# Moving the stores of the expert results from ScalarE's queue to SyncE's

### Which function is being tuned?

```python
x = x + 0.5 * _L0_ffn_ref(_layernorm(x), ...)   # experts, top 2 of 8, and a shared one
x = x + _L0_attn_ref(_layernorm(x), ...)
x = x + 0.5 * _L0_ffn_ref(_layernorm(x), ...)
x = x + 0.5 * _L1_ffn_ref(_layernorm(x), ...)
x = x + _L1_attn_ref(_layernorm(x), ...)
x = x + 0.5 * _L1_ffn_ref(_layernorm(x), ...)

def _L0_ffn_ref(x, ...):
    idx = jax.lax.top_k(biased, TOP_K)[1]
    cw = jnp.sum(jax.nn.one_hot(idx, E) * weights[..., None], axis=1)
    h1 = jnp.einsum('td,efd->etf', xt, w1) + b1[:, None, :]
    h3 = jnp.einsum('td,efd->etf', xt, w3) + b3[:, None, :]
    a = swiglu(h1 * h3)
    y = jnp.einsum('etf,edf->etd', a, w2) + b2[:, None, :]
    routed = jnp.einsum('te,etd->td', cw, y)
    ...
    return (routed + shared).reshape(inp_shape)
```

### What does the change do?

ScalarE's step 4 of a unit ends with the copy. The wait for that copy, the wait for the gathers of the first pass, and the store itself stand in step 4 of SyncE's program, at the places where the order string of SyncE has that step of the unit. The order strings are as before, and ScalarE still waits, before it overwrites one of the two buffers, for the store of two units earlier.

```diff
@@ scalar_program, experts(l, g, u, k), k == 4 @@
                     if load_index(use) >= 2:
                         on.wait_ge(y_stored[i], 16 * (load_index(use) // 2))
                     mark(act.copy(s.y[:], ring["units", "y", l, g, u][:]), "y", *use)
-                    on.wait_ge(*s.by_scalar.at("y", *use))
-                    if l and u < 2:
-                        on.wait_ge(fetched[0], 16 * 2 * T * (groups[g].end // 2))
-                        on.wait_ge(fetched[1], 16 * 2 * T * (groups[g].end // 2))
-                    act.dma_start(y_dram[g][u * N:(u + 1) * N, :].rearrange("(s p) d -> p s d", p=P),
-                                  s.y[:].rearrange("p (s d) -> p s d", d=D)).then_inc(y_stored[i], 16)
@@ sync_program, experts(l, g, u, k) @@
                         clear_ends(l, g)
                         for i in range(3):
                             load_rows((l, g, i))
+                elif k == 4:
+                    use = (l, g, u)
+                    s = unit_lanes[u % 2]
+                    on.wait_ge(*s.by_scalar.at("y", *use))
+                    if l and u < 2:
+                        on.wait_ge(fetched[0], 16 * 2 * T * (groups[g].end // 2))
+                        on.wait_ge(fetched[1], 16 * 2 * T * (groups[g].end // 2))
+                    i = load_index(use) % 2
+                    sp.dma_start(y_dram[g][u * N:(u + 1) * N, :].rearrange("(s p) d -> p s d", p=P),
+                                 s.y[:].rearrange("p (s d) -> p s d", d=D)).then_inc(y_stored[i], 16)
                 elif k == 1 and u + 3 < groups[g].units:
                     load_rows((l, g, u + 3))
```

### What did one profiled run look like?

One profiled execution on the slowest core, in us unless ns is written; L12 is line 12 of the kernel. 1 busy time (PEld: TensorE's weight loads), 2 busy tenths in 40 slices (PEclk: granted clock), 3 DMA queues, 4 the chain that ended last, 5 costly groups with the idle time before them and its releaser, 6 DMA issues.

```text
span 1379.9 us, 40033 instructions
## 1 busy us (share of the span) xinstructions
PE 1207.2 (87%) x14553; PEld 924.7 (67%) x14553; DVE 1151.3 (83%) x3632; ACT 728.6 (53%) x1220; POOL 681.7 (49%) x727
## 2 busy tenths in 40 slices
PE   1266997988989998888997899999999999999998
PEld 0133765766777776666786677778777767777776
DVE  4889998999888999899997888777897778977885
ACT  0254554535544545534544576665774565655762
POOL 0156666776677778777777542321053434430000
PEclk9977999999999999999999999999998899989999
DMA  9001442433354333222334422121111010100000
GB/s 312 1 25 56 103 114 78 114 83 84 87 123 108 90 105 86 79 68 80 101 99 121 86 56 51 41 64 35 36 29 31 23 28 22 35 14 2 18 18 25
DMA packets 171808, 94.15 MB, mean 68 GB/s; under 512 B 98411, under 2 KB 163078, under 8 KB 171366
## 3 DMA queue, kind: packets, MB, share of 16 engines
q1 hardware_dynamic: 111686, 34.26, 10.4%
q0 software_dynamic: 16384, 33.59, 8.8%
q10 hardware_dynamic: 43552, 23.74, 6.2%
HBM read 25.98 MB, written 45.61 MB: 52 GB/s over the span
## 4 chain that ended last, share of the span: by engine, by line
PE 42%; DVE 28%; POOL 11%; issue 10%; ACT 4%; DMA 2%; SPq 1%; ACTq 0%; POOLq 0%; DVEq 0%
PE bank L655 6%; POOL rows L1595 5%; PE bank L712 4%; POOL y_in L1612 4%; PE bank L689 2%; DVE heads_store L927 2%; DVE x L959 2%; PE bank L869 2%; PE bank L648 2%; PE bank L526 2%; PE bank L669 2%; PE sums L886 2%; PE bank L739 2%; DVE stats_head L916 1%; DVE heads_store L1007 1%
## 5 line engine op out<-in xcount | busy, mean ns | idle before, releaser
L1612 POOL DMA_INDIRECT y_in<-ys,r_result x256 | 277.8, 1085 | 76.0 <-issue 72.1
L1595 POOL DMA_INDIRECT rows<-store,r_slot x256 | 264.7, 1034 | 89.1 <-issue 75.3
L655 PE MATMUL bank<-u_xp,w_hi 128*128 128x128 f16 x2432 | 252.4, 221 | 0.2 <-DMA u_xp<-rows 0.2
L655 PE MATMUL bank<-u_xp,w_lo 128*128 128x128 f16 x1216 | 232.0, 220 | 0.0
L655 PEld LDWEIGHTS bank<-u_xp,w_hi 128*128 x2432 | 189.9, 98 | 45.1 <-issue 2.8
L648 PE MATMUL bank<-r_member,by_expert 128*128 128x512 bf16 x304 | 116.8, 384 | 8.1 <-issue 2.1
L655 PEld LDWEIGHTS bank<-u_xp,w_lo 128*128 x1216 | 119.1, 98 | 1.6
L526 PE MATMUL bank<-heads_store,w_hi 128*128 128x512 f16 x256 | 82.3, 405 | 2.2 <-DVE u_linear_even L1204 2.0
L712 PE MATMUL bank<-w_packed,heads_store 128*128 128x128 f32 x512 | 81.2, 305 | 1.1 <-DVE heads_store L1235 1.1
L1564 POOL TENSOR_SCALAR ve_front<-mv_front 128x4 f32<-128x4 f32 x16 | 3.5, 219 | 153.1 <-DVE mv_front L920 152.7
L1564 POOL TENSOR_SCALAR ve_last<-mv_last 128x4 f32<-128x4 f32 x16 | 3.1, 193 | 151.9 <-DVE mv_last L920 151.8
(11 more groups left out here) (338 smaller groups left out, 3320.6 us busy)
## 6 DMA issues: line engine op xcount, KB each, us to landing
ys<-u_y_even ACTq DMA_DIRECT2D x38, 256.0 KB
ys<-u_y_odd ACTq DMA_DIRECT2D x38, 256.0 KB
u_xp<-rows SPq DMA_TRANSPOSE x304
x<-x_dram SPq DMA_DIRECT2D x16, 256.0 KB, 7.0
rows<-store,r_slot POOLq DMA_INDIRECT x256
y_in<-ys,r_result POOLq DMA_INDIRECT x256
out_dram<-x SPq DMA_DIRECT2D x16, 256.0 KB
rows<-blank SPq DMA_DIRECT2D x48, 64.0 KB
```

The lines of the kernel that those rows point to most:

```text
L655: ins = pe.matmul(B[:, of_block[j]], of_expert(wp, e, 2 * part + which), xp_rows[:, xp, of_block[j]], start=False, stop=(n == 2 and j == P ...
L1595: pool.indirect_dma_start(row_dram[g], bass.IndirectOffsetOnAxis(route.slot[g][:, i, t:t + 1].bitcast(U32), 0), rows[:, groups[g].first * ...
L1612: pool.indirect_dma_start(fetch.y[i][:, t, k, :], None, y_dram[g], bass.IndirectOffsetOnAxis(route.result[g][:, k, t0 + t:t0 + t + 1].bitc ...
```

### How long did it take before?

| what | us |
|---|---|
| median of 3 runs | 1384.9 |
| lowest and highest | 1381.68, 1385.15 |
| the profiled execution, its own time | 1381.68 |
| its span in the trace | 1379.9 |

### What happened to the run time?

Change in run time: +0.73%.

The changed kernel took 1395.0 us (median of 19 runs, 1386.14 to 1401.72), the kernel before 1381.7 us (19 runs, 1376.73 to 1393.4). The ratio is 1.0073, with a 95% interval of 1.0052 to 1.0093: slower by about 10 us. (The two medians lie 13.3 us apart; over all 36 executions of the changed kernel the median is 1393.0 us.) The span of the profiled execution is 1391.5 us, 11.6 us more than before.

What follows compares the result with a forecast made beforehand. The prediction took the last-ended chain, mostly PE (42%) and DVE (28%) with ACT at 4%, as the bound. From 1384.9 us it took 3 us of freed ScalarE time and added no loss: 1382 us, within 1371 to 1396.

Steps and rivals of the forecast that it cites:

- 34 us of ScalarE come free, 3 us of them on the path: ScalarE, 76 units: dropping copy wait and store issue frees about 0.45 us each, 34 us; 3 us allowed on the path.
- Within a group a later load costs nothing, as loads run three units ahead: SyncE inside a group: loads run three units ahead, so a load delayed behind a store costs nothing.
- At a group's start the clears and loads wait for the store of the last unit but one, but there is room: SyncE at group starts: after copy ends at 776.2, clears 4.3 and four loads 5.3 give 786, before PE at 791.32.
- the sum: Whole kernel: 1384.9 - 3 = 1382 us, with no loss from the move to SyncE included.
- a store that lands late and holds the gathers: SyncE: stores queued among transposes land late, holding ScalarE's next copy or the gathers; 2 us per group start; slower 0.25.
- The other side: Six group starts run late, or late stores hold ScalarE's copy or gathers: 2 us each, 12 us, 1394 us; slower 0.25.
- ACTq at 0% of the chain that ended last: Kernel before, 1379.9 us span: ACTq's share of the chain that ended last, given as 0%, beside ACT at 4%.

### Why was the prediction wrong?

The forecast was 1382 us, a small gain or no change; the kernel became slower by 0.73% (0.52% to 0.93%), 1395.0 us beside 1381.7 us. (The forecast was 3 us off 1384.9 us, the median of 3 executions; of 19 it was 1381.7, so its gain stood for 1379 us.) Main cause: SyncE works through its program in order, and at a change of groups the moved stores stand around the next group's clears and first loads. With only the last four stores of each group moved (24 of 76) the kernel took 1396.23 us beside 1383.41 us, ratio 1.011 (1.0064 to 1.0156), the whole loss; with the other 52 moved and those four left on ScalarE it took 1383.34 us, ratio 1.0007 (0.9981 to 1.0034), none of it.

- **34 us of ScalarE come free, 3 us of them on the path.** Too large. After a copy, ScalarE's next instruction used to start 1.08 us after the copy's start and now starts 0.49 us after it, but only in some 42 of the 76 expert units; in 27 it starts no sooner. In all 20.6 us came free and not 34. And in four units ScalarE's copy now waited for an earlier store to empty its buffer, 9.6 us in all, where it had not waited at all. A gain on the path did not show either: with 52 of the 76 stores moved, those not at a group's end, the ratio was 1.0007. An estimate of 3 us x 52/76 = 2 us, a ratio of 0.9985, lies just inside that run's interval (from 0.9981), so a gain of this size is unlikely but not excluded.
- **Within a group a later load costs nothing, as loads run three units ahead.** Held, as far as the traces show: in the third group the changed kernel was 7.9 us late at the fourth unit and 8.5 us at the last but one. The stores themselves did suffer from the company of the loads, as ScalarE's new waits for its buffers show (9.6 us), but without a cost in time: with 52 stores moved these waits were 9.2 us and the ratio 1.0007. About 20 MB changed queues (q10, which lost it, from 23.74 to 3.81 MB; q1 from 34.26 to 54.19), and the mean rate was 68 GB/s in both kernels. The Trainium skill, page "DMA: Bandwidth & Descriptors", section "Issuing engines are not separate DMA queues", says that DMAs started by any engine run on the same 16 DMA engines, and that starting them from several engines saves only the time that the start takes. The traces agree: the mean rate did not change with the issuing engine.
- **At a group's start the clears and loads wait for the store of the last unit but one, but there is room.** This step failed. It was worked out for the last group alone, where it was right (its first unit was delayed no further), and then taken for every group start, of which five have an old group ahead. At the third group's start the kernel before has 12.5 us from the start of the old group's last-but-one copy (370.38) to PE's first matmul of the new group (382.86), against 15.7 us (775.59 to 791.32) in the group that was looked at. With the terms of the forecast alone, copy 0.6, clears 4.3 and four loads 5.3, 10.2 us, even 12.5 would have been enough. What the changed kernel took was 15.8 us, from a copy at 371.37 to PE's first use of the rows at 387.14: copy 0.6, clears 5.5 with the gap ahead of them, 3.3 until the loads began, which wait for the clears to land (377.5 to 380.81), four loads at 1.4 each, and 0.7 for the landing of the rows. So the sum lacked the landing of the clears, a wait of 2.8 us by the trace, and some smaller terms. PE waited for rows and the kernel came out about 4 us late from there, 1 us of which it had before. (In this execution 1.4 us of that went by at a clock of 0.50 just ahead of the wait; in two others with late loads and the full clock there PE waited 3.10 and 2.71 us for the first rows.) With the three stores ahead of each group's last one back on ScalarE (1385.67 us, ratio 1.0027, 0.9993 to 1.0061) the loads began at 368.69, as before the change (368.27), and this delay was gone.
- **The last unit's store had no term in the sum.** This is the second step that failed: the store was named only as a rival, as a store that lands late and holds the gathers. It stands behind the eight clears and 12 to 16 loads of the next group, since SyncE's order has them ahead of it. One store went out 13.9 us after its copy's start (513.76 to 527.62) against 0.6 us before, and GpSimd's first gather waited 5.79 us for it; over the execution those waits grew from 1.8 to 13.4 us. With only the last unit's store back on ScalarE they were 1.9 us, and the delays of 5 and 3 us after the fourth and fifth group starts were gone from the trace; in time that kernel took 1388.88 us, ratio 1.0045 (1.0013 to 1.0078), so part of the loss stayed.
- **The other side.** Late group starts and late gathers, put at 2 us for each of six starts, 12 us in all, are what happened, at a chance of 0.25 given to slower. That the total came close is luck: three starts cost 7, 5 and 3 us in the trace, the others nothing, and about 5 us came back later. The 1395.0 us also lies inside the stated range of 1371 to 1396 us, at its far end.

The forecast started from ACTq at 0% of the chain that ended last. That said only that the store did no harm where it was. The Trainium skill, page "DMA: Bandwidth & Descriptors", section "Anatomy of one DMA — SWDGE (gpsimd) path", says that DMA engines do not wait on semaphores and that the wait is made by the issuing sequencer before dispatch. The trace agrees for SyncE: in the changed kernel its queue waits 194.9 + 120.9 us for ScalarE's copies, and all that stands behind a store in its program waits too.

The clock is not the cause: executions of both kernels at the same granted clock lie about 9 us apart, 1395.2 beside 1386.4 us at 0.952 or less and 1386.9 beside 1377.4 us at 0.958 or more.

What stays open: how the 7 us at the third group divide between late rows, late gathers and the clock, which in the changed kernel stood at 0.50 twice there for about 3 us (with the last store back on ScalarE 5.6 us of the 7 remained, in one execution), and whether storing a group's last unit ahead of the next group's loads on SyncE could keep both; that wasn't tried.

### What carries over to other kernels?

Moving a DMA with a late wait to another engine's queue puts that wait ahead of everything behind it in that engine's program; read the destination's order at the changes of stage, not in the steady state, and do it for each of them, as slack measured at one (15.7 us here) does not hold at the next (12.5 us), and count in the sum each wait for a landing, which here was 3.3 us of 15.8. Ask both questions of the moved instruction: what now waits behind it, and what it now waits behind. If a change moves many alike instructions, a run that moves only those near the stage changes, and one that moves only the rest, finds the cause: here 1396.23 us for the 24 stores near the changes and 1383.34 us for the other 52.

### What was not expected?

The time freed on ScalarE, 20.6 us over the 76 units and 0.59 us where it came free, gave nothing that 10 executions could show (ratio 1.0007 with 52 stores moved). And delays in this closely coupled kernel can stay whole for a while, with ScalarE idle for 48% of the span: 7.9 us at the fourth unit of the third group were 8.2 at the first unit of the fourth, 117 us later. Not all stays: about 2 us came back within the fourth group and 3 us near the end.
